# Where the decay matrix lies before it is multiplied: PSUM for VectorE's chunks, SBUF for GpSimd's

### Which function is being tuned?

```python
# one direction, K=4 of them, R=6 heads of DH=32 channels, N=16 states
dt = softplus(dts + dtb)
decay = exp(dt * As)
xu = dt[..., None] * us
def step(h, inp):
    dec, xu_t, b_t, c_t = inp
    h = dec[:, :, None, None] * h + xu_t[..., None] * b_t[:, :, None, :]
    y = einsum('bkdn,bkn->bkd', h, c_t)
    return (h, y)
h0 = zeros(...)
_, ys = scan(step, h0, (decay, xu, Bs, Cs))
ys = ys + us * Ds
```

### What was edited?

On even chunks the exponential is written back over its argument in PSUM bank 2, and VectorE's product reads it there, in the order (t, r) as it lies. On odd chunks it goes to the SBUF ring as before, for GpSimd. `log_decay` of an even chunk, which writes that bank again, now waits for VectorE's product of two chunks earlier; before, it waited for the exponential of two chunks earlier. ScalarE no longer waits for the ring on even chunks.

```diff
-        def weigh_g(eng, c):
-            return eng.tensor_tensor(mk[:, c % WRING].rearrange("p (r t) -> p r t", r=R), ee[:, c % WRING].rearrange("p (r t) -> p r t", r=R),
+        def weigh_g(eng, c, decays):
+            return eng.tensor_tensor(mk[:, c % WRING].rearrange("p (r t) -> p r t", r=R), decays,
                                      gm3[:, c, :].unsqueeze(1).broadcast_to((128, R, Q)), ALU.mult)
...
                     def log_decay(c):

                         pe.wait_ge(r_ready, n0 + (c + 1))
-                        reuse(pe, e_ready, n0, c, 2)
+                        if c >= 2:
+                            if on_pool(o, c - 2):
+                                pe.wait_ge(e_ready, n0 + (c - 1))
+                            else:
+                                weighed(pe, img, o, c - 2)
...
                     def decay(c):
                         act.wait_ge(d_ready, n0 + (c + 1))
-                        if c >= WRING:
-                            weighed(act, img, o, c - WRING)
-                        ac(ee[:, c % WRING, :].rearrange("p (r t) -> p r t", r=R), bank[2 + c % 2][:, 0:R * Q].rearrange("p (t r) -> p r t", r=R), ACT.Exp).then_inc(e_ready, 1)
+                        d = bank[2 + c % 2][:, 0:R * Q]
+                        if on_pool(o, c):
+                            if c >= WRING:
+                                weighed(act, img, o, c - WRING)
+                            ac(ee[:, c % WRING, :].rearrange("p (r t) -> p r t", r=R), d.rearrange("p (t r) -> p r t", r=R), ACT.Exp).then_inc(e_ready, 1)
+                        else:
+                            ac(d, d, ACT.Exp).then_inc(e_ready, 1)
...
-                        weigh_g(nc.gpsimd, c).then_inc(m_pool, 1)
+                        weigh_g(nc.gpsimd, c, ee[:, c % WRING].rearrange("p (r t) -> p r t", r=R)).then_inc(m_pool, 1)
...
-                        weigh_g(v, c).then_inc(m_dve, 1)
+                        weigh_g(v, c, bank[2 + c % 2][:, 0:R * Q].rearrange("p (t r) -> p r t", r=R)).then_inc(m_dve, 1)
```

### What does the profiler show before the change?

The page is one execution under the profiler, slowest core; times in us unless marked ns, Lnnn a source line. Parts: engine busy times, 40 slices in busy tenths (PEclk is TensorE's granted clock), DMA queues, the critical chain, the costliest instruction groups (busy, mean ns, idle before and its releaser), DMA issues.

```text
span 1435.7 us, 45893 instructions; the slowest of 8 cores (1430.2 to 1435.7 us)
## 1 busy us (share of the span) xinstructions
PE 1313.5 (91%) x19992; PEld 927.7 (65%) x19992; DVE 846.7 (59%) x1338; ACT 664.9 (46%) x1506; POOL 433.1 (30%) x665
## 2 busy tenths in 40 slices
PE   5899999998999998889989999999898999888897
PEld 5877863455557865557888778534555578554577
DVE  2512248949962369994453222598698524799654
ACT  2344314446654446654333443144466543566451
POOL 7000000006763126664220000000266540486541
PEclk9999999999999999989989999999999999899999
DMA  5000000001000010020010000000100000100001
GB/s 84 2 1 1 1 1 0 1 1 26 4 3 3 3 24 3 4 46 3 13 34 2 1 1 1 0 0 1 24 4 4 3 2 2 24 4 4 2 3 45
DMA packets 25734, 13.86 MB, mean 10 GB/s; under 512 B 24704, under 2 KB 25280, under 8 KB 25408
## 3 DMA queue, kind: packets, MB, share of 16 engines
q1 hardware_dynamic: 24336, 10.62, 3.7%
q10 hardware_dynamic: 1200, 0.30, 0.2%
HBM read 4.57 MB, written 3.15 MB: 5 GB/s over the span
## 4 chain that ended last, share of the span: by engine, by line
PE 77%; DVE 13%; issue 5%; ACT 2%; DMA 1%; DVEq 1%; ACTq 0%; SPq 0%; PEldq 0%
PE bank L905 9%; PE bank L666 7%; PE bank L654 7%; PE bank L888 5%; PE bank L848 5%; PE bank L813 5%; PE bank L714 4%; PE bank L834 4%; PE bank L740 4%; PE bank L752 4%; DVE arena L1378 4%; PE bank L786 4%; PE bank L634 3%; PE bank L527 3%; DVE r L1458 3%
## 5 line engine op out<-in xcount | busy, mean ns | idle before, releaser
L1206 POOL TENSOR_TENSOR arena<-wsuf,arena 128x96 f32<-128x96 f32 x256 | 125.1, 507 | 398.6 <-ACT wsuf L1082 398.6
L1458 DVE TENSOR_TENSOR r<-a,tri 128x768 f16<-128x768 f16 x256 | 212.4, 831 | 6.7 <-PE bank L813 6.7
L382 POOL TENSOR_TENSOR arena<-arena 128x384 f32<-128x384 f32 x128 | 148.9, 1163 | 132.3 <-ACT arena L1108 117.1
L1108 ACT ACTIVATE arena<-bank 128x384 f32<-128x384 f32 x256 | 126.0, 492 | 132.8 <-PE bank L813 132.3
L1206 POOL TENSOR_TENSOR arena<-ecum,arena 128x96 f32<-128x96 f32 x256 | 116.1, 476 | 126.5 <-PE bank L888 113.8
L813 PE MATMUL bank<-r,after 128*128 128x384 f16 x512 | 128.2, 333 | 27.5 <-DVE r L1458 25.9
L1507 DVE TENSOR_TENSOR arena<-arena,bank 96x512 f32<-96x512 f32 x64 | 63.8, 997 | 142.8 <-PE bank L905 142.8
L905 PE MATMUL bank<-arena 32*32 32x128 f32 x3072 | 139.6, 274 | 1.6 <-ACT arena L1139 1.6
L1043 ACT ACTIVATE arena<-arena 96x256 f32<-96x256 f32 x256 | 136.4, 534 | 2.6 <-DVEq L343 2.6
L1139 ACT ACTIVATE arena<-bank 96x512 f32<-96x512 f32 x128 | 75.6, 594 | 127.7 <-PE bank L888 127.7
L995 ACT ACTIVATE arena<-bank,bias 128x384 f32<-128x384 f32 x144 | 83.3, 581 | 107.6 <-PE bank L654 104.4
(11 more groups left out here) (166 smaller groups left out, 2090.3 us busy)
## 6 DMA issues: line engine op xcount, KB each, us to landing
arena<-dec SPq DMA_DIRECT2D x4, 780.0 KB, 7.3
arena<-in_x SPq DMA_DIRECT2D x2, 1536.0 KB, 12.9
out<-arena SPq DMA_DIRECT2D x8, 384.0 KB, 3.0
cst<-in_consts SPq DMA_DIRECT2D x1, 483.0 KB, 5.7
wbc<-in_wbc SPq DMA_DIRECT2D x1, 192.0 KB, 5.6
arena<-in_W2T ACTq DMA_DIRECT2D x1, 144.0 KB, 8.1
arena<-in_W ACTq DMA_DIRECT2D x1, 144.0 KB, 14.0
w1t<-in_W1T SPq DMA_DIRECT2D x1, 144.0 KB, 14.2
```

The costliest lines, as they stand in the source:

```text
L382: return eng.tensor_tensor(mk[:, c % WRING].rearrange("p (r t) -> p r t", r=R), ee[:, c % WRING].rearrange("p (r t) -> p r t", r=R), gm3[: ...
L1206: return tt(own_rows(c), rc(weight)[:, c, :].rearrange("p (g r) -> p g r", g=HALF).unsqueeze(3).broadcast_to((128, HALF, RH, N)), tok3[:, ...
L1458: v.tensor_tensor(r16[:, c % 2].rearrange("p k (t r) -> p k t r", r=R), a16[:, :, R * c:R * c + R].unsqueeze(2).broadcast_to((128, 2, Q, R ...
```

### What were the times without the change?

| | before |
|---|---|
| median of 3 runs | 1442.59 us |
| the three runs | 1440.85, 1442.59, 1493.52 us |
| the profiled execution's own time | 1437.59 us |
| its span, slowest core (of 1430.2 to 1435.7) | 1435.7 us |
| PE (TensorE) busy | 1313.5 us, 91% |
| PEld (weight load) busy | 927.7 us, 65% |
| DVE (VectorE) busy | 846.7 us, 59% |
| ACT (ScalarE) busy | 664.9 us, 46% |
| POOL (GpSimd) busy | 433.1 us, 30% |
| chain that ended last | PE 77%, DVE 13%, issue 5%, ACT 2%, others under 2% each |

### Did it help?

The edit saved 1.5% of the run time.

| | before | after |
|---|---|---|
| median of the runs, side by side | 1444.05 us | 1422.09 us |
| ratio, 95% interval | | 0.9848 (0.9812 to 0.9883) |
| the profiled execution's own time | 1437.59 us | 1420.97 us |
| its span, slowest core | 1435.7 us | 1419.2 us |
| DVE busy | 846.7 us | 798.3 us |

What follows compares the result with a forecast made beforehand. It took TensorE and VectorE, both nearly full, to bound the chunk loop. It counted 2 us saved on VectorE's product and 1 us lost to the new wait, about -1 us on 1442.6: 1441 us, between 1427 and 1458.

Steps and rivals of the forecast that it cites:

- VectorE and TensorE bound the chunk loop: Chunk loop: both engines nearly full, PE 13.68 and DVE 14.12 of 15 us in a first-pass stretch.
- the product takes about 547 ns from PSUM: VectorE's product of 384 elements: same cost per element and fixed part from PSUM, so about 547 ns.
- the disturbance of 62 ns: In the product's mean of 609 ns: avoiding it saves at most 8 us, of which 2 us were counted.
- VectorE's side of the sum: VectorE's work for two chunks, 2967 ns with spread_a at 831; only the product's disturbance could go, at most 8 us.
- the new wait costs nothing where TensorE is late: log_decay of even chunks: the product ended 0.33 us before the matmul began, so the wait costs nothing there.
- never stops VectorE where VectorE is late: VectorE has 831 + 348 ns of work before needing the matmul's bank, against about 0.5 us; 1 us counted for jitter.
- The feared slower side: TensorE stalls about 0.25 us on most even chunks, 32 us, giving 1475 us; slower by over 2% had chance 0.10.

Runs made afterwards that it cites:

- the operand alone: Kernel before, with VectorE's product reading the next chunk's turned u in PSUM, old log_decay wait, an added turn_u wait: 0.9914 of the kernel before.
- the wait alone: Kernel before, product still from SBUF, with only log_decay's new wait for VectorE's product of two chunks earlier: 1.0027 of the kernel before.
- both with other data: Kernel before, product reading the next chunk's turned u in PSUM, plus log_decay's new wait; ScalarE still writes to SBUF: 0.9831 of the kernel before.

### Why was the prediction wrong?

The main cause: VectorE set the pace of the two second passes (102.5 of 105.3 us busy), and about a third of its `spread_a` instances were stopped for some 0.7 us each by a product that GpSimd had started just before. The change cut these from 82 to 17 of 256 on the slowest core, `spread_a`'s mean fell from 831 to 650 ns, and the second passes fell from about 105 to 93.6 us each. With GpSimd's product cut to one head of six and nothing else changed, the second passes took 90.8 and 92.8 us and the kernel 0.984 of its time before, as with the change (0.985).

The prediction was 1441 us, between 1427 and 1458; measured were 1422. Point by point:

- It said that VectorE and TensorE bound the chunk loop. That was right for the loop as a whole, but it didn't separate the passes. In the first passes TensorE sets the pace, and some 12 us less of VectorE work gained nothing; VectorE's 85.9 us busy of 91.5 there were full of stopped `spread_a`, and fell to 72.8. In the second passes VectorE sets it, and they gained 11.8 and 10.8 us.
- It said that the product takes about 547 ns from PSUM. It took 546, and the disturbance of 62 ns vanished altogether, 8 us, of which the prediction counted 2.
- **The step that failed** is VectorE's side of the sum: "Its mean of 609 holds 62 ns of disturbance; if a PSUM operand avoids that, 128 x 62 ns = 8 us would be saved at most." It looked for disturbance only in the instruction that the change rewrites, and put `spread_a` in at 831 ns as if that were its own length. `spread_a` took 0.55 us on average where GpSimd was idle at its start (93 of 256). So 831 - 550 = 281 ns of disturbance, 256 x 281 ns = 72 us, lay in it, nine times that of the product; 57 of the 72 went when GpSimd's product was cut short. The change took 46 us of it away, by moving the instants at which the two engines start.
- It said that the new wait costs nothing where TensorE is late and never stops VectorE where VectorE is late. TensorE did wait, 12.0 us in 18 places, not 1 us. Before, it stood idle for `spread_a` instead, 14.5 and 12.6 us in the two second passes; after, for the product, 4.5 and 4.7 us (means of the cores). `scale_u` on VectorE waited for TensorE 52.2 us in the whole kernel against 18.6, but that isn't the new wait's doing: with GpSimd's product cut short and the old wait it was 45.3 us. The first passes show no loss beyond 1.3 us. The feared slower side, a stall on most even chunks and 1475 us, didn't come. What it missed is that a wait also sets when the exponential is done, and with it when GpSimd starts. With a product that reads other data from PSUM the kernel took 0.991 of its time before with the old wait and 0.983 with the new one: there the wait is worth 0.8%, and the second passes fell from 100.3 and 102.1 to 94.6 and 96.2 us.
- Why does the wait help only with the operand in PSUM? With an SBUF operand, the product itself is stopped at times (1.25 us in one place, in place of 0.54), and TensorE, which now waits for it, stands still: 26.0 us in 24 places on the slowest core. With the new wait alone `spread_a` was stopped half as often in the first image's second pass (13 times of 64 in place of 27, means of the cores) and VectorE did 6.0 us less there, but that time is lost in this way, and the kernel took 1.0027 of its time before. This is read from the trace. A lower granted clock in those passes, 0.93 against 0.98 and 0.97 before, may have taken a part of it, and no run separates the two.

How GpSimd's start moved can be counted in the traces, by the VectorE instruction that had started last. On the slowest core of the kernel before, 58 of GpSimd's 128 products started in VectorE's product, 22 in `add_inner`, 40 in `spread_a` and 6 in `scale_u`; after, 13, 4, 83 and 26. A start in the product or in `add_inner` catches the `spread_a` that follows: before, on all eight cores, a `spread_a` over 0.9 us followed within the span of 639 of 693 such GpSimd products. After a start in `spread_a` that happened in 10 of 273. Why the wait puts it just there isn't settled: it may follow from the lengths of all the instructions in a round of four chunks, but no run changed these one by one.

The clock isn't the cause: TensorE's granted clock was 0.95 to 1.00 of 2.4 GHz on every core in the second passes of both kernels (medians 0.98 and 0.97 before, 1.00 after). With 83 us of TensorE work in a pass that is some 2 us, on the engine that wasn't the limit there before. And with the operand alone in PSUM the clock in the second pass of image 1 was 0.99 to 1.00 on every core, and the pass still took 100.3 us, VectorE busy 99.2. Where TensorE sets the pace the clock does show: the first pass of image 2 took 93.7 us after the change at a granted clock of 0.96 to 0.98 on seven of the cores, 90.9 us on the one at 1.00, and 90.3 us in a second profile of the changed kernel at 0.99 to 1.00. So the 1.3 us of loss there goes with the clock.

The Trainium skill, page "SBUF — State Buffer", section "SBUF: two separate sides", describes one port pair that VectorE and GpSimd share as an exclusive lock, taken by a VectorE instruction with two SBUF inputs or by GpSimd's, whichever starts first. This case's traces agree: VectorE's product took 728 ns on average from SBUF and 544 from PSUM when GpSimd was running at its start, against 544 and 546 when it wasn't (slowest cores of the two kernels with both inputs in SBUF and GpSimd's full product, and of three with one in PSUM).

### What carries over to other kernels?

Before costing a change, compare the mean of every instruction on the limiting engine with its shortest or undisturbed length, not only of the one that is rewritten: the difference is what timing can give or take. On VectorE beside a busy GpSimd, a product with one input in PSUM was out of GpSimd's reach here (544 ns), and one with both inputs in SBUF wasn't (728 ns on average). And ask for each pass which engine sets its pace: 12 us less of VectorE work was worth nothing in a first pass here, and 15 us less was worth 11 in a second pass. A new wait that looks harmless moves the start of everything behind it, so ask what the other engine will be doing when the next sensitive instruction starts.

### What did the runs show of the hardware?

Who starts first decides in nearly every case. In five kernels (before, after, the wait alone, the operand alone, and both with other data), on their slowest cores, `spread_a` took 0.55 us on average when it started 0.05 to 0.45 us ahead of GpSimd's product (190 cases), and 1.24 us when it started 0.05 to 0.45 us behind it (259 cases). In ten of the 259 it still took under 0.6 us, and there GpSimd's product took 1.5 to 2.0 us. The loss hardly depends on how far behind it was within that range: by tenths of a microsecond the averages lie between 1.13 and 1.29 us.

The loss is uneven. Where `spread_a` was first, GpSimd's product took 1.22 us on average, against 1.0 when VectorE was idle at its start; where GpSimd was first, `spread_a` took 0.7 us more and GpSimd's product 1.15 us. So losing cost VectorE about three times what it cost GpSimd, as far as the spans of GpSimd, which the profile gives only roughly, can tell.

`add_inner`, with one input in PSUM, took 1.31 us with GpSimd running at its start and 1.29 without; `scale_u`, with an input in PSUM as well, 0.35 us either way. ScalarE's exponential took 476 ns written in place in PSUM against 492 written to SBUF; the order in which it reads and writes the elements differs between the two as well.
